# A two-layer routed feed-forward stage: from sixteen masked expert products to one fetched matrix per group of eight tokens

### Which function is being tuned?

```python
flat = x.reshape(-1, x.shape[-1])                       # 512 x 64
route = jnp.repeat(route_id, n_tok // route_id.shape[0])  # 64 ids, 8 tokens each
h = relu(flat @ Wi.T + bi)                              # 512 x 128
for l in range(2):
    shared = (jnp.einsum('nd,shd->snh', h, Ws[l]) + bs[l][:, None, :]).mean(axis=0)
    routed = jnp.zeros_like(h)
    for e in range(16):
        ye = h @ Wr[l, e].T + br[l, e]
        routed = routed + jnp.where((route == e)[:, None], ye, 0.0)
    h = relu(shared + routed + h)
out = h @ Wo.T + bo
```

### What does the change do?

One expert matrix pair for each group of eight tokens.

The tokens of the last stage are laid out by (row, image, column), so that eight neighbours share a route; they make 64 groups in four chunks of 16. The SP queue reads the route of each group into a register and fetches that expert's two matrices (128 x 2 x 128, 128 KB) into a place of that group alone: groups 0 to 27 after the last weight transfer and before the gates, 28 to 63 after the last gate row. The transfer of the table `late`, which has the routes, now stands before that of `w1`. The single transfer of all experts, GpSimd's additions, the masks and the 32 masked products are gone. Each layer's hidden activations are written into a zeroed tile with a pitch of 40 columns for 8, so that a window of 32 columns holds one group's tokens and zeros; it is the stationary operand, and the group's matrix is the moving one. Sixteen such products fill a chunk, token by row. VectorE adds the expert's bias, made by eight small products before the layer norm that follows the expert mixture (in place of two larger ones before the last layer norm); a product with the identity turns the chunk back on top of the shared product, and ScalarE applies the ReLU. GpSimd clears the two spaced tiles after the embedding.

```diff
+OWN, FETCH_FIRST = 43, 28
...
             sp.dma_start(w_qkvg[:, :, :, :], I["qkvg"]).then_inc(dma["qkvg"], 16)
+            sp.dma_start(late[:, :], I["late"]).then_inc(dma["late"], 16)
...
-            sp.dma_start(wr_t[:, :, :], I["wr_t"]).then_inc(dma["wr_t"], 16)
+            by_expert = I["wr_t"].rearrange("h (l e) o -> h l e o", l=NL)
+            def fetch_routed(q, first, last):
+                for g in range(first, last):
+                    y, b = g // B, g % B
+                    e = q.value_load(route[0:1, b * NP + y:b * NP + y + 1], min_val=0, max_val=NE - 1)
+                    q.dma_start(routed_weights(g), by_expert[:, :, bass.ds(e, 1), :].rearrange("h l e o -> h l (e o)")).then_inc(dma_routed[g // CHUNK], 16)
+            sp.wait_ge(dma["late"], 16)
+            fetch_routed(sp, 0, FETCH_FIRST)
             sp.wait_ge(c_kept, 1)
...
+            sp.wait_ge(proj_made, 2 * 4)
+            sp.wait_ge(o_made, 2)
+            sp.wait_ge(h1_made, 1)
+            fetch_routed(sp, FETCH_FIRST, GROUPS)
             sp.wait_ge(h4_ready, 1)
...
+            pe.wait_ge(mask_ready, 1)
+            for l in range(NL):
+                for c in range(J):
+                    last = mm(bank[BR_BANKS[l]][:, c * P:(c + 1) * P], mask_t[:, c * P:(c + 1) * P], br[:, l, :], start=True, stop=True)
+                last.then_inc(bias_made, 1)
             keep_warm(WARM["norm_2"])
...
-            pe.wait_ge(mask_ready, 1)
-            for l in range(NL):
-                mm(bank[FFN_BANKS[l]][:, :], br[:, l, :], mask_t[:, :], start=True, stop=False)
             keep_warm(WARM["norm_3"], 2)
...
-            for l in range(NL):
-                acc = bank[FFN_BANKS[l]][:, :]
-                keep_warm(WARM["layer"], 2)
-                for e in range(NE):
-                    n = l * NE + e
-                    for k, cols in enumerate(HALVES if e == 0 else (slice(0, N),)):
-                        pe.wait_ge(hm_ready, l * (NE + 1) + e + (k if e == 0 else 1) + 1)
-                        last = mm(acc[:, cols], wr_t[:, n, :], hm[:, n % 4, cols], start=False, stop=(e == NE - 1))
-                    last.then_inc(hm_used, 1)
+            def turn_back(n):
+                c = n % J
+                pe.wait_ge(token_kept, n + 1)
+                mm(bank[HID_BANKS[c]][:, 0:P], ffn_t[:, c, :], ident, start=False, stop=True).then_inc(ffn_made, 1)
+            for n in range(NL * J):
+                l, c = n // J, n % J
+                pe.wait_ge(ffn_relu, n + 1)
+                if l == 0:
+                    pe.wait_ge(dma_routed[c], 16 * CHUNK)
+                for k in range(4):
+                    for t in range(4):
+                        g = CHUNK * c + 4 * t + k
+                        last = mm(bank[TOKEN_BANKS[c]][32 * t:32 * t + 32, 0:HID], window(l, g), routed_weights(g)[:, l, :], start=(k == 0), stop=(k == 3))
+                last.then_inc(token_made, 1)
+                mm(bank[HID_BANKS[c]][:, 0:P], ws_t[:, l, :], groups(l, CHUNK * c, CHUNK), start=True, stop=False)
+                if n > 0:
+                    turn_back(n - 1)
+            turn_back(NL * J - 1)
```

More of the change, by code:

```diff
@@ L62 @@
 WO_BANK = 2
-WI_BANKS = (1, 4)
-FFN_BANKS = (7, 0)
+OUT_BANK = 1
+BR_BANKS = (6, 7)
+TOKEN_BANKS = (1, 2, 3, 7)
+HID_BANKS = (4, 0, 5, 6)
+GROUPS = N // NP
+CHUNK = GROUPS // J
+PITCH = 40
+OWN, FETCH_FIRST = 43, 28
 GATE_STEP = 4
 WARM = dict(start=9, embedding=3, norm_0=9, turned_0=4, att_turned=1, norm_1=6,
-            turned_1=4, norm_2=10, turned_2=2, filter=1, norm_3=2, turned_3=1, layer=4)
+            turned_1=4, norm_2=10, turned_2=2, filter=1, norm_3=2, turned_3=1)
 def build_tower(nc, I, out):
@@ L183, in build_tower @@
         c_t = room[0:D, 9 * N:10 * N]
-        prod = wide[:, 4 * N:6 * N].rearrange("p (i n) -> p i n", i=2)
+        prod = wide[:, 5 * N:7 * N].rearrange("p (i n) -> p i n", i=2)
         half = sb("half", [P, N])
@@ L194, in build_tower @@
         route_f = sb("route_f", [P, NP, B])
-        route_x = sb("route_x", [P, N])
         mask_t = sb("mask_t", [NE, N])
-        wr_t = sb("wr_t", [HID, NL * NE, HID])
         ws_t = sb("ws_t", [HID, NL, HID])
[L199 to L204, removed]
+        x4_t = room[0:D, 9 * N:10 * N]
+        bias_t = room[:, 0:2 * N].rearrange("p (l c o) -> p l c o", l=NL, c=J)
+        ffn_t = room[:, 2 * N:3 * N].rearrange("p (c o) -> p c o", c=J)
+        ffn_out = room[:, 3 * N:4 * N]
+        spaced_two = sb("spaced_two", [HID, GROUPS * PITCH])
+        spaced = (wide[:, 0:GROUPS * PITCH], spaced_two[:, :])
+        w_own = sb("w_own", [HID, OWN, NL, HID])
+        w_room = room[:, 6 * N:9 * N].rearrange("p (g l o) -> p g l o", l=NL, o=HID)
+        w_qkvg_old = w_qkvg[:, :, :, :].rearrange("p m h d -> p (m h d)").rearrange("p (g l o) -> p g l o", l=NL, o=HID)
+        w_wo_old = wo_rows[:, :, :].rearrange("p h d -> p (h d)").rearrange("p (g l o) -> p g l o", l=NL, o=HID)
+        w_mn_old = mn_t[:, :, :].unsqueeze(1)
+        w_gexp_old = gexp[:, :, :, :].rearrange("p h l b -> p (h l b)").rearrange("p (g l o) -> p g l o", l=NL, o=HID)
+        dma = {n: sem("dma_" + n) for n in ("pos", "early", "late", "wp", "qkvg", "wo", "w2e", "gates_out", "out")}
         dma_x = [sem(f"dma_x{k}") for k in range(KB // 2)]
         dma_gates = [sem(f"dma_gates{u}") for u in range(RING)]
+        dma_routed = [sem(f"dma_routed{c}") for c in range(J)]
         dma_w1 = [sem(f"dma_w1_{k}") for k in range(4)]
@@ L240, in build_tower @@
         ws_kept = sem("ws_kept")
-        wr_summed = sem("wr_summed")
+        spaced_clear = sem("spaced_clear")
+        bias_made = sem("bias_made")
+        bias_kept = sem("bias_kept")
         logit_made = sem("logit_made")
@@ L269, in build_tower @@
         ffn_relu = sem("ffn_relu")
-        hm_ready = sem("hm_ready")
-        hm_used = sem("hm_used")
+        token_made = sem("token_made")
+        token_kept = sem("token_kept")
         t5_made = sem("t5_made")
@@ L275, in build_tower, with routed_weights, groups, window @@
         h1_kept = sem("h1_kept")
+        def routed_weights(g):
+            for tile, n in ((w_own, OWN), (w_qkvg_old, 8), (w_room, 6), (w_gexp_old, 4), (w_wo_old, 2), (w_mn_old, 1)):
+                if g < n:
+                    return tile[:, g, :, :]
+                g -= n
+        def groups(l, first, count):
+            return spaced[l][:, first * PITCH:(first + count) * PITCH].rearrange("p (g c) -> p g c", c=PITCH)[:, :, 0:NP]
+        def window(l, g):
+            first = g * PITCH - g % 4 * NP
+            return spaced[l][:, first:first + 32]
         def over(first):
@@ L297, in _ @@
                 sp.dma_start(wo_rows[j * HC:(j + 1) * HC, :, :], I["wo_diag"][j * HC:(j + 1) * HC, :, j * D:(j + 1) * D]).then_inc(dma["wo"], 16)
-            sp.dma_start(late[:, :], I["late"]).then_inc(dma["late"], 16)
             sp.dma_start(w2e[:, :, :], I["w2e"]).then_inc(dma["w2e"], 16)
-            sp.dma_start(wr_t[:, :, :], I["wr_t"]).then_inc(dma["wr_t"], 16)
+            by_expert = I["wr_t"].rearrange("h (l e) o -> h l e o", l=NL)
[6 more added lines that the diff above has]
+            fetch_routed(sp, 0, FETCH_FIRST)
             sp.wait_ge(c_kept, 1)
@@ L351, in _ @@
             pool.wait_ge(wc_ready, 1)
[L352 to L358, removed]
+            pool.wait_ge(emb_made, 1)
+            for l in range(NL):
+                nc.gpsimd.memset(spaced[l], 0.0).then_inc(spaced_clear, 1)
+            pool.wait_ge(spaced_clear, NL)
         @block.scalar
@@ L432, in _ @@
                 A(xp[0:D, cols], bank[X3_BANKS[k]][0:D, HALVES[0]], ACT.Copy).then_inc(xp_top, 1)
+            for l in range(NL):
+                act.wait_ge(bias_made, l + 1)
+                A(bias_t[:, l, :, :].rearrange("p c o -> p (c o)"), bank[BR_BANKS[l]][:, :], ACT.Copy).then_inc(bias_kept, 1)
             act.wait_ge(conv_made, 1)
@@ L438, in _ @@
                 act.wait_ge(x4_turned, k + 1)
[L439 to L442, removed]
+                A(x4_t[:, cols].rearrange("p (y b x) -> p y b x", b=B, x=NP),
+                  bank[X4_BANKS[k]][0:D, HALVES[0]].rearrange("p (y x b) -> p y b x", b=B, x=NP), ACT.Copy).then_inc(x4_kept, 1)
+            act.wait_ge(spaced_clear, NL)
             for l in range(NL):
-                act.wait_ge(hm_used, (l + 1) * NE)
-                for cols in HALVES:
-                    A(hf[:, l + 1, cols], bank[FFN_BANKS[l]][:, cols], ACT.Relu, bias=bs[:, l:l + 1]).then_inc(ffn_relu, 1)
+                for c in range(J):
+                    act.wait_ge(ffn_made, J * l + c + 1)
+                    A(groups(l, CHUNK * c, CHUNK), bank[HID_BANKS[c]][:, 0:P].rearrange("p (g x) -> p g x", x=NP), ACT.Relu,
+                      bias=bi[:, 0:1] if l == 0 else bs[:, l - 1:l]).then_inc(ffn_relu, 1)
+            for c in range(J):
+                act.wait_ge(ffn_made, J * NL + c + 1)
+                A(ffn_out[:, c * P:(c + 1) * P].rearrange("p (y x b) -> p y b x", b=B, x=NP),
```

(35 more changed lines are left out.)

### What does the profiler show before the change?

How to read it: one execution, slowest core, us unless ns; L and a number is a source line. 1 busy time by engine, 2 the same in 40 slices (tenths; PEclk the granted TensorE clock), 3 DMA queues, 4 the chain that set the end, 5 groups by cost and what they waited for, 6 DMA issues and landing times.

```text
span 158.5 us, 2317 instructions
## 1 busy us (share of the span) xinstructions
PE 149.9 (95%) x850; PEld 69.5 (44%) x850; DVE 91.2 (58%) x201; ACT 59.8 (38%) x112; POOL 15.5 (10%) x22
## 2 busy tenths in 40 slices
PE   6999999979998999999999999779999999999993
PEld 2145898954332232333322233354265544444442
DVE  0005134351852499976677779964925698378811
ACT  3034315545965956666666663002011300020001
POOL 5000013000006992000000000000000000000000
PEclk9999999999999999999999999986999999999998
DMA  4999999900002665666534444000000000000000
GB/s 144 403 343 245 224 375 430 409 25 0 2 0 61 201 210 162 198 213 204 195 142 135 140 157 134 14 0 0 4 0 0 0 0 0 0 0 0 0 4 33
DMA packets 8385, 19.05 MB, mean 120 GB/s; under 512 B 2419, under 2 KB 2803, under 8 KB 7990
## 3 DMA queue, kind: packets, MB, share of 16 engines
q1 hardware_dynamic: 8368, 18.90, 36.9%
q10 hardware_dynamic: 6, 0.01, 0.0%
HBM read 18.64 MB, written 0.26 MB: 119 GB/s over the span
## 4 chain that ended last, share of the span: by engine, by line
PE 83%; DVE 7%; issue 3%; DMA 3%; ACT 2%; SPq 0%; DVEq 0%; ACTq 0%
PE banks L756 19%; PE banks L857 18%; PE banks L765 15%; PE banks L627 6%; PE banks L675 5%; DVE wide L562 3%; PE banks L826 3%; DMA wide<-in_patches 3%; PE banks L649 2%; PE banks L633 2%; PE banks L804 2%; PE banks L719 1%; PE banks L735 1%; ACT hb L425 1%; PE banks L841 1%
## 5 line engine op out<-in xcount | busy, mean ns | idle before, releaser
L425 ACT ACTIVATE hb<-banks,late 128x512 f32<-128x512 f32 x64 | 38.8, 688 | 19.1 <-PE banks L756 19.1
L756 PE MATMUL banks<-x_two,w_two 64*128 64x512 f32 x128 | 32.3, 618 | 0.9 <-ACT hb L425 0.9
L765 PE MATMUL banks<-hb,w2e 128*64 128x512 f32 x128 | 30.3, 602 | 0.0
L562 DVE TENSOR_TENSOR wide<-banks,room 128x512 f32<-128x512 f32 x31 | 21.3, 686 | 12.4 <-PE banks L765 7.4
L857 PE MATMUL banks<-wide,wr_t 128*128 128x512 f32 (+1 forms) x68 | 28.0, 570 | 0.2 <-DVE wide L602 0.2
L602 DVE SCALAR_TENSOR_TENSOR wide<-route_x,wide 128x512 f32<-128x512 f32 (+1 forms) x34 | 21.1, 658 | 8.4 <-ACT wide L446 3.3
L568 DVE TENSOR_TENSOR half<-half,wide 128x512 f32<-128x512 f32 x30 | 21.9, 728 | 1.0
L627 PE MATMUL banks<-zeros 128*128 128x512 bf16 x60 | 18.9, 452 | 1.3 <-POOL zeros L333 1.3
L756 PEld LDWEIGHTS banks<-x_two,w_two 64*128 64x128 f32 x128 | 10.9, 185 | 21.0 <-ACT hb L425 11.3
L857 PEld LDWEIGHTS banks<-wide,wr_t 128*128 128x128 f32 x68 | 12.7, 190 | 14.8 <-issue 11.8
L765 PEld LDWEIGHTS banks<-hb,w2e 128*64 128x64 f32 x128 | 7.9, 136 | 20.2 <-issue 10.5
(11 more groups left out here) (119 smaller groups left out, 102.9 us busy)
## 6 DMA issues: line engine op xcount, KB each, us to landing
room<-gates_dram SPq DMA_DIRECT2D x64, 128.0 KB, 3.1
w_two<-in_w SPq DMA_DIRECT2D x8, 256.0 KB, 10.3
w2e<-in_w2e SPq DMA_DIRECT2D x1, 2048.0 KB, 14.0
wr_t<-in_wr_t SPq DMA_DIRECT2D x1, 2048.0 KB, 18.4
wide<-in_patches SPq DMA_DIRECT2D x3, 512.0 KB, 5.0
w_qkvg<-in_qkvg SPq DMA_DIRECT2D x1, 1024.0 KB, 8.5
late<-in_late SPq DMA_DIRECT2D x1, 620.5 KB, 11.3
wo_rows<-in_wo_diag SPq DMA_DIRECT2D x4, 64.0 KB, 10.7
```

Source lines behind the costliest of these rows:

```text
L425: A(hb[:, s % HELD, :], bank[Z_BANKS[s % QUAD]][:, :], ACT.Relu, bias=b1_t[:, e:e + 1]).then_inc(h_relu, 1)
L562: V.tensor_tensor(prod[:, i % 2, :], bank[Y_BANKS[i % QUAD]][:, :], gates_sb[:, u, :], ALU.mult).then_inc(prod_ready, 1)
L756: last = mm(bank[Z_BANKS[(2 * i + r) % QUAD]][:, :], w1_two[rows, i, :], x2_two[rows, :], start=True, stop=True)
L765: last = mm(bank[Y_BANKS[i % QUAD]][k * D:(k + 1) * D, :], w2e[:, k * E // 2 + i, :], hb[:, (2 * i + k) % HELD, :], start=True, stop=True)
```

### How fast was the old version?

| what | value |
|---|---|
| time, median of 3 runs (range) | 162.63 us (160.47 to 162.74) |
| profiled execution: time, span | 160.37 us, 158.5 us |
| TensorE busy | 149.9 us (95%) |
| VectorE busy | 91.2 us (58%) |
| ScalarE busy | 59.8 us (38%) |
| bytes moved by DMA | 19.05 MB |
| mean granted TensorE clock | 0.986 of full speed |

### What was expected?

TensorE was taken to set the last stage's pace, if matrices arrived in time: a gain of 9 to 13 us less about 2 us for bias products, net 7 to 11 us; expected 153 us, range 146 to 166 us.

### What happened to the run time?

Run time went up by 7.7%.

| what | before | after |
|---|---|---|
| time, median (range) of 10 runs each | 161.33 us (159.9 to 163.56) | 173.07 us (171.6 to 174.8) |
| ratio after / before, 95% interval | | 1.0768 [1.0718, 1.0818] |
| span of the profiled execution | 158.5 us | 172.5 us |

The change makes the kernel 7.7% slower.

A forecast was written before the change was run, and what follows sets the result against it.

The forecast's parts named there:

- The step that failed: On the SP queue: one routed fetch, its register read priced by no row, expected at 0.8 to 1.1 us from gate transfers.
- The route to slower: On the SP queue: fetches of 1.3 us, gates 5 us late, last matrix near 149 us, time about 170 us; slower overall 0.26.
- the forecast's own cost: On the SP queue: 0.8 to 1.1 us a fetch; up to about 1.0 us each, fetches end near 133 us.
- The late gates: On the SP queue, after the first 28 fetches: gates starting 5 us late if a fetch takes 1.3 us.
- TensorE's gain: In the last stage: one expert per token instead of sixteen, 16 to 20 us for 29.1, a gain of 9 to 13 us.
- the two layers: TensorE's last stage, from 125.1 to 154.2 us before, 29.1 us; expected at 16 to 20 us after.
- the bound of 58 ns: Last stage: each 128-column pass priced from the projections, so a chunk's 32 passes take at most 1.9 us.
- The bias products: Ahead of the products of zeros that outlast the layer norm after the mixture: 1.98 us before, about 2 us more on the path.
- the net of 7 to 11 us: Whole kernel: TensorE's gain of 9 to 13 us in the last stage, less about 2 us for the bias products.

### Why was the prediction wrong?

The forecast was 153 us with a range of 146 to 166 us; the kernel after takes 173.07 us. The forecast took a fetch for 0.8 to 1.1 us of the SP queue, and held that up to about 1.0 us each every matrix would be in place when TensorE asks for it.

- **Main cause: the price of a routed fetch on one queue.** A fetch takes 1.30 us of the SP queue, not 0.8 to 1.1 us. The queue's work is one line: 28 fetches, the gates' 65 transfers, 36 fetches; at 1.30 us and a little more a fetch it ends at 155.5 us, and the last matrix is in use at 157.6 us. TensorE has stood idle for 15.0 us by then. With the route replaced by a constant, and transfers, bytes and queue kept, the kernel took 148.6 us instead of 173.07 us, and TensorE waited for no fetch.
- **The step that failed** is the one that sized a fetch, at 0.8 to 1.1 us, by the gate transfers, which go out every 0.75 us with their waits. Those have fixed addresses and read no register. A routed fetch adds a read into a register (0.27 us), arithmetic on it (0.15 us and less), a check and gaps. With the read kept but its value unused, a fetch took 1.13 us and the kernel 163.72 us; with no read at all it took 0.65 us. So the read with its arithmetic is 0.48 us and the address from the register 0.17 us.
- **The route to slower was the one named, and its 170 us came near 173.07 us in part by luck.** The prediction gave "a fetch of 1.3 us" about 170 us, and a chance of 0.26 to slower as a whole. It had the gates 5 us late and the last matrix at 149 us; they were 8.8 us late and it landed at 157.4 us, mainly because the fetches began 2.8 us later than assumed and the first 28 took 1.35 us each. The rest of the kernel then took less than assumed: from that matrix it was 16.8 us to the 174.27 us of the profiled execution, where the forecast left 21 us.
- **Near the upper end of the forecast's own cost there was already no gain.** At 1.13 us a fetch the kernel took 163.72 us in the one run made, against a median of 160.21 us (159.63 to 164.71) for the kernel before in the same set; at 0.65 us it took 148.6 us. The 36 fetches behind the gates alone turn each 0.2 us more in a fetch into 7 us.
- **The late gates are no second cause.** The gates come 8.8 us late, but with 22 fetches ahead of them they were on time, and the kernel still took 171.62 us: the fetches moved behind the gates end almost as late (the last goes out at 153.2 us, against 154.9). The stretch between hides no fetch: it is 49 us of gate rows in which the queue waits 17 times for VectorE, 9.7 us in all. No run put fetches there, or on a second queue, so what that would give is open.
- **TensorE's gain was real.** The prediction gave the two layers 16 to 20 us for 29.1 us. A chunk's 16 products took 1.08 us at full clock, 34 ns a pass (the bound of 58 ns came from two column strips; there are four). With constant routes, the time from the stage's first product to the output's transfer was 146.03 − 127.00 = 19.0 us, and 156.38 − 123.15 = 33.2 us before (rows below): 14.2 us less, above the 9 to 13 us forecast, although the first two chunks ran at a low clock. In the kernel after the same stretch is 170.36 − 136.53 = 33.8 us: the wait of 15.0 us takes the whole gain.
- **The bias products cost more than the 2 us forecast.** From the start of the mixture's last sum to the next turn of the tokens it was 4.8 us before (104.79 to 109.62) and 8.5 us after (114.62 to 123.12), 3.7 us more, and 3.7 us more with constant routes too (105.08 to 113.59). Eight small products (sixteen passes, 3.75 us at a granted clock of 0.54) stand in front of the ten products of zeros; the forecast took them at the 1.98 us of the two larger ones, which ran at a clock of 1.00. The low clock is not new there: it was 0.57 before the change.
- **The size of the transfers was no part of it.** 25.39 MB in 25,653 packets moved in the slow kernel, 25.36 MB in 25,650 in the one with constant routes that takes 14% less time. The DMA engines were a third busy while fetches ran.

The rows of the kernel before from which the last readings are taken, TensorE and then the SP queue:

```profile
104.79 1.06 PE L804 MATMUL banks<-early,wide 128*128 128x64 f32 x8
109.62 1.09 PE L633 MATMUL banks<-early,xn 128*64 128x128 f32 x16
123.15 1.13 PE L848 MATMUL banks<-room,late 64*128 64x256 f32 x4
156.38 0.36 SPq L314 DMA_DIRECT2D out<-h  x1
```

The net of the stage and the bias products with constant routes, 14.2 − 3.7 = 10.5 us, lies in the net of 7 to 11 us that was forecast, because the two terms missed in opposite directions. The forecast was near on TensorE and wrong on the queue that feeds it.

### What carries over to other kernels?

Price a transfer whose address is read at run time as a chain of instructions on its queue, not as a copy of a transfer with a fixed address: here it was 1.30 us against 0.65 us. Add up all that one queue has to issue before the last consumer needs it, and compare that sum with the free time: moving six fetches from one side of the gates to the other changed the time by 1.5 us at the medians, halving a fetch by 24 us. When a stage's products shrink to a third (here from 28.0 us to eight times 1.08 us at full clock), look first at whether their operands can arrive in the time that is left.

### What did the runs show of the hardware?

Four column strips of 32 stationary columns took 34 ns a pass of 128 columns, two strips of 64 took 58 ns in the attention's projections (7.4 us for 128 passes), and the full width before an estimated 103 ns (a quarter of the 0.41 us that a pass of 512 columns took). The Trainium skill, in "TensorEngine Tiling (Array Packing)", section "Theoretical Speedup", gives up to two times for 64 and up to four times for 32; here, by that estimate, it was 1.8 and 3.0 times.

The granted clock fell in TensorE's long wait and was still low when work resumed. The windows of the kernel after over the 15 us wait, the time behind it and the next: stretch, length, busy us of PE, PEld, DVE, ACT, POOL, granted clock, DMA share, GB/s.

```profile
142.60:157.50 14.90, 0.00 (x0) 0.00 (x0) 0.00 (x0) 0.35 (x1) 0.00 (x0) 0.63 0.33 97
157.50:164.00 6.50, 6.43 (x88) 5.18 (x92) 0.58 (x2) 0.69 (x2) 0.00 (x0) 0.54 0.01 3
164.00:170.00 6.00, 5.87 (x110) 4.83 (x102) 0.97 (x4) 1.79 (x5) 0.00 (x0) 1.00 0.00 0
```

So a late operand costs its wait and then a slow start: the chunk behind the wait took 1.94 us for 1.08 us at full clock (0.54 of 2.4 GHz is nearly the level of 1.2 GHz).

A read of one word from SBUF into a register of the SP queue took 0.27 us and the arithmetic behind it 0.15 us, in each of 64 fetches, and nothing in the rows shows one fetch's read overlapping the issue of the one before it.
